# Adaptive FFN on 8 cores: three LoRA products and the bound of w8 moved into unit 11, their additions ahead of its output

## The chip, the cores and the metric

The kernel runs on the 8 cores of one Trainium2 chip, each core on its own 4 of the 32 samples. The metric is the time of one execution in microseconds of the device, that of the slowest core.

## The reference

A grouped 1-D convolution with a conditioning term, then a linear layer with four LoRA experts mixed by a softmax router, added to the input:

```python
h = conv1d(x, weight, 9 taps, padding 4, 4 groups) + (c @ c_weight.T)[:, :, None] + bias   # x: (32, 128, 2048)
y = einsum('bth,oh->bto', h, W_base) + b_base                                             # W_base: (2048, 2048)
z = einsum('bth,erh->bter', h, lora_A[active])                                            # 4 experts, rank 8
contribs = einsum('bter,eor->bteo', z, lora_B[active]) * 2.0
alpha = softmax(log(domain_prior[active] + 1e-12) + h @ router_W.T + router_b, over the 4 experts)
out = x + y + einsum('bteo,bte->bto', contribs, alpha)
```

## The kernel before

Each float32 operand is split into two float16 halves, "high" and "low", after scaling by a power of two; a product is the sum of high by high, low by high and high by low. The scale comes from a bound: sums of absolute values on ScalarE (`sum_w`), a maximum over 32 rows on VectorE (`spread_w`), a product with a matrix of ones on TensorE (`bound`, line 1021, one column) that spreads it over all rows, and a few instructions of one column on VectorE (`scale_w`, lines 632 and 636). ScalarE then makes the high halves of a block (`high_w`, line 495), VectorE the low ones (`low_w`, line 718), two of each for a block of W.

W has 16 blocks of 128 output rows. A **unit** is one block times the hidden rows h of some samples: units 0 to 9 are blocks 0 to 4 with samples 0 and 1, then with samples 2 and 3; units 10 to 19 are blocks 5 to 14 with all 4 samples (512 columns); units 20 and 21 are the halves of block 15. A unit has three parts on TensorE: part 0 and part 1 take the high and the low half of W by high h (lines 1115 and 1119, 16 matmuls each), part 2 takes high W by low h (line 1134, 16 matmuls). They add up in the PSUM bank Y[u % 2]. `leave(u)` on VectorE (line 734, one instruction for a sample) adds the result to the residual `xres`; unit u waits for `y_free`, that is for `leave(u - 2)`.

The LoRA part needs z of all hidden rows, whose products ride along in units 7 and 8. VectorE makes logits and softmax, `scale_z` cuts z into halves, TensorE turns it (`turn`, line 1156) behind unit 10, ScalarE copies it out (`copy_zT`, line 536). A **LoRA product** `lora(b)` is then one matmul for a block (line 1144) into slot b % 3 of the PSUM tensor C; from the fourth on it waits with `l_free` until `add_lora(b - 3)` on VectorE (line 748, four instructions) has added the slot to `xres`. `LORA_AFTER` says behind which block which products stand: 0 to 2 in `first_loras`, behind unit 11 (block 6); 3 to 5 right behind them; 6 to 8 behind unit 12 (block 7); then one a block.

The order on every engine is written out by hand, and each engine takes its instructions in that order. In each later unit, `bound` of the block two ahead stands behind the eighth matmul. The sync engine's queue holds all loads and stores in one order: a store of a block waits for its `leave` and its `add_lora`, the reload of its place in `xres` for the store, and the load of a block of W for the low halves of the block four before. The first two pieces of the convolution run in float32 (`conv_whole`), in both kernels.

Of the kernel before, what the change touches and what calls it, by code (L numbers as in the profile page):

```python
# [68 lines left out]
def adaln_ffn(nc, xc, xr, tconv, ctx_w, cw, wt, ar, loraB, b_base, active, out):  # L69
    with ExitStack() as ctx:  # L70
# [184 lines left out]
        def sums_of(key):  # L255
            first, n = COLUMNS[key]
            bank_ = Z if B_BANK[key] == "Z" else E_
            return bank_[:, COL - NBOUND + first:COL - NBOUND + first + n]
# [9 lines left out]
        def w_half(ap, half):  # L268
            return ap[:, half * HKB * P:(half + 1) * HKB * P]
# [4 lines left out]
        def of(ts):  # L274
            return slice(ts[0] * P, ts[1] * P)
# [346 lines left out]
        def _(dve):  # L622
# [85 lines left out]
            def scale_w(b):  # L708
                c = slice(b, b + 1)
                take(f"w{b}", wi[:, c])  # L710
                scale(ws[:, c], wi[:, c]).then_inc(w_scale, 1)
                dve.wait_ge(w_scale, b + 1)
                link(invert(wu[:, c], ws[:, c]))

            def low_w(b, half):
                dve.wait_ge(w_scale, b + 1)
                dve.wait_ge(w_hi, 2 * b + half + 1)
                nc.vector.scalar_tensor_tensor(out=w_half(W16[:, b % WS, 1, :], half), in0=w_half(raw[:, b % RAW, :], half),  # L718
                                               scalar=ws[:, b:b + 1], in1=w_half(W16[:, b % WS, 0, :], half),
                                               op0=ALU.mult, op1=ALU.subtract).then_inc(w_lo, 1)  # L720
# [3 lines left out]
            def leave(u):  # L724
                b, ts = UNITS[u]
                nc.vector.tensor_scalar(yinv[:, b, ts[0]:ts[1]], hu[:, ts[0]:ts[1]], wu[:, b:b + 1], 0.25, ALU.mult, ALU.mult).then_inc(y_undo, 1)
                dve.wait_ge(y_undo, u + 1)
                dve.wait_ge(biased, b + 1)
                dve.wait_ge(y_done, u + 1)
                if b in added:  # L730
                    dve.wait_ge(l_free, b + 1)
                for t in range(*ts):
                    cols = slice(t * P, (t + 1) * P)
                    ins = nc.vector.scalar_tensor_tensor(out=xres[:, b % NX, cols], in0=Y[u % 2][:, cols], scalar=yinv[:, b, t:t + 1],  # L734
                                                         in1=xres[:, b % NX, cols], op0=ALU.mult, op1=ALU.add)
                ins.then_inc(y_free, 1)
                left.add(b)

            def add_lora(b):
                if b == 0:  # L740
                    dve.wait_ge(z_ready, 2)
                dve.wait_ge(biased, b + 1)
                dve.wait_ge(l_done, b + 1)
                if b in left:
                    dve.wait_ge(y_free, LAST[b] + 1)
                for t in range(NT):
                    cols = slice(t * P, (t + 1) * P)
                    ins = nc.vector.scalar_tensor_tensor(out=xres[:, b % NX, cols], in0=C[:, b % 3, cols], scalar=linv[:, t:t + 1],  # L748
                                                         in1=xres[:, b % NX, cols], op0=ALU.mult, op1=ALU.add)
                ins.then_inc(l_free, 1)  # L750
                added.add(b)
# [235 lines left out]
            leave(9)  # L987
            scale_z()
            leave(10)
            leave(11)  # L990
            scale_w(8)
            add_lora(0)
            low_w(8, 0)
            add_lora(1)
            low_w(8, 1)
            add_lora(2)

            for b in range(NSPLIT + 2, NOB):

# [14 lines left out]
        def _(pe):  # L1014
            def bound(key):
                first, n = COLUMNS[key]
                pe.wait_ge(ready, R_AT[key])
                if B_PREV[key]:

                    pe.wait_ge(taken, T_AT[B_PREV[key]])  # L1020
                nc.tensor.matmul(sums_of(key), ones[:, :], q4[:, :] if key == "q" else bm[:, first:first + n],
                                 start=True, stop=True).then_inc(bounded, 1)
# [73 lines left out]
            def unit_part(u, part_, z=None, beside=None):  # L1096

                b, ts = UNITS[u]
                o = Y[u % 2][:, of(ts)]
                if part_ == 0:  # L1100
                    if u == 0:
                        pe.wait_ge(ctx_left, 1)
                        for s in range(5):
                            pe.wait_ge(h_hi[s], 1)
                    if u == NSPLIT:
                        for s in range(5, NSTEP):
                            pe.wait_ge(h_hi[s], 1)
                    if u >= 2:
                        pe.wait_ge(y_free, u - 1)
                if part_ < 2:  # L1110
                    pe.wait_ge(w_lo, 2 * b + part_ + 1)
                    for kb in range(part_ * HKB, (part_ + 1) * HKB):
                        hh = h16[:, 0, kb, ts[0]:ts[1], :].rearrange("p t c -> p (t c)")
                        w0, w1 = W16[:, b % WS, 0, kb * P:(kb + 1) * P], W16[:, b % WS, 1, kb * P:(kb + 1) * P]
                        nc.tensor.matmul(o, w0, hh, start=kb == 0, stop=False)  # L1115
                        if z:
                            next(z)
                            next(z)
                        nc.tensor.matmul(o, w1, hh, start=False, stop=False)  # L1119
                        if z:  # L1120
                            next(z)
                            next(z)
                        if beside and kb in beside:
                            beside[kb]()
                else:
                    if u == 0:
                        for s in range(5):
                            pe.wait_ge(h_lo[s], 1)
                    if u == NSPLIT:
                        for s in range(5, NSTEP):  # L1130
                            pe.wait_ge(h_lo[s], 1)
                    for kb in range(KB):
                        hl = h16[:, 1, kb, ts[0]:ts[1], :].rearrange("p t c -> p (t c)")
                        my = nc.tensor.matmul(o, W16[:, b % WS, 0, kb * P:(kb + 1) * P], hl, start=False, stop=kb == KB - 1)  # L1134
                    my.then_inc(y_done, 1)

            def unit(u, z=None, beside=None):
                for part_ in range(3):
                    unit_part(u, part_, z, beside)
# [7 lines left out]
            def first_loras():  # L1147
                pe.wait_ge(zT_ready, 1)
                pe.wait_ge(b_lo, 1)
                for l in LORA_AFTER[NSPLIT]:  # L1150
                    lora(l)

            def turn():
                pe.wait_ge(z_ready, 1)
                for t in range(NT):
                    nc.tensor.transpose(Q[:, t * P:(t + 1) * P], zcat[:, t, :], ident[:, :]).then_inc(z_turned, 1)
# [66 lines left out]
            bound("z")  # L1223
            unit_part(10, 2)
            turn()
            unit(11)
            first_loras()
            bound("w8")
            for l in LORA_AFTER[NSPLIT + 1]:
                lora(l)  # L1230
            for b in range(NSPLIT + 2, NOB):
# [55 lines left out]
```

## Time and profile before

| what | us |
|---|---|
| median of 3 runs | 244.73 (239.96 to 244.91) |
| profiled execution | 244.16 |
| its span, slowest core (core 5) | 242.3 |
| spans of the 8 cores | 237.9 to 242.3 |
| TensorE busy | 223.6 (92%) |
| VectorE busy | 143.6 (59%) |
| ScalarE busy | 111.9 (46%) |

The rows below are from core 5 where no other is named. PE is TensorE's matmul, PEld its weight load, DVE is VectorE, ACT is ScalarE. A matmul's time in a row is from its first reading to its modelled end and overlaps the next one's; what counts is the distance from start to start.

### The profile page before, as it was taken

Reading aid. Unit: us, or ns where it says so; the run is one execution under the profiler, and the core shown is the slowest. Engines: PE = TensorE matmul, PEld = TensorE weight load, DVE = VectorE, ACT = ScalarE, POOL = GpSimd, SP = SyncE. Lnnn points to the kernel's source line nnn. Section 1 sums busy time; section 2 is a strip of 40 time slices with the busy share of each in tenths; the row PEclk is TensorE's granted clock in tenths of the full one; section 3 lists DMA queues with packets and bytes.
Section 4 is the critical chain, followed back from the end, with each engine's and each line's share of the span. In section 5 each row is a group of like instructions: output and inputs, shape, how many; then the busy total and the mean of one; then the engine's idle time right before and its main releaser. Section 6 shows DMA issues by size and latency. Waiting matters only on the chain.

```text
span 242.3 us, 4144 instructions; the slowest of 8 cores (237.9 to 242.3 us)
## 1 busy us (share of the span) xinstructions
PE 223.6 (92%) x1606; PEld 147.3 (61%) x1606; DVE 143.6 (59%) x408; ACT 111.9 (46%) x132; POOL 17.0 (7%) x25
## 2 busy tenths in 40 slices
PE   2797999999996999999996399999999999999994
PEld 2586999788985889984442144444444444444584
DVE  6579989997669898261403845656382735623221
ACT  2568899998199994100001544433461713310000
POOL 4000005881000000000000000000000000000000
PEclk9999999888999799999999779889999999999999
DMA  6959997567925008700000437465534110101010
GB/s 142 303 176 284 319 277 242 183 221 227 263 65 231 0 3 276 289 3 0 0 3 1 130 87 260 141 208 216 167 136 131 46 43 1 45 3 43 0 66 23
DMA packets 9476, 31.83 MB, mean 131 GB/s; under 512 B 1360, under 2 KB 1872, under 8 KB 7312
## 3 DMA queue, kind: packets, MB, share of 16 engines
q1 hardware_dynamic: 9216, 30.47, 39.4%
q0 software_dynamic: 240, 1.09, 1.7%
q8 instruction: 13, 0.21, 0.4%
q14 instruction: 7, 0.06, 0.1%
HBM read 27.36 MB, written 4.19 MB: 130 GB/s over the span
## 4 chain that ended last, share of the span: by engine, by line
PE 87%; DVE 5%; issue 2%; DMA 2%; ACT 1%; SPq 0%; DVEq 0%; ACTq 0%
PE Y L1115 25%; PE Y L1119 24%; PE Y L1134 24%; PE C L1038 10%; PE C L1054 2%; DMA xf<-xc 2%; PE C L1144 1%; DVE xres L748 1%; PE Z L1089 1%; ACT junk L457 1%; DVE xh L681 1%; DVE xres L734 1%; DVE hs L691 1%; DVE W L718 0%; ACT W L495 0%
## 5 line engine op out<-in xcount | busy, mean ns | idle before, releaser
L1115 PE MATMUL Y<-h,W 128*128 128x256 f16 (+1 forms) x352 | 109.6, 332 | 2.4 <-issue 2.4
L1119 PE MATMUL Y<-h,W 128*128 128x256 f16 (+1 forms) x352 | 109.7, 332 | 0.0
L495 ACT ACTIVATE W<-raw,ws 128x1024 f16<-128x1024 f32 x32 | 35.6, 1140 | 59.2 <-DVE ws L636 58.7
L1134 PE MATMUL Y<-h,W 128*128 128x256 f16 (+1 forms) x352 | 60.6, 326 | 0.0
L734 DVE SCALAR_TENSOR_TENSOR xres<-Y,yinv,xres 128x128 f32<-128x128 f32 x64 | 18.6, 345 | 61.8 <-PE Y L1134 61.5
L1115 PEld LDWEIGHTS Y<-h,W 128*128 128x128 f16 x352 | 35.5, 101 | 25.4 <-issue 6.9
L1119 PEld LDWEIGHTS Y<-h,W 128*128 128x128 f16 x352 | 35.4, 100 | 21.6 <-issue 3.6
L1134 PEld LDWEIGHTS Y<-h,W 128*128 128x128 f16 x352 | 34.5, 99 | 21.9 <-issue 3.1
L718 DVE SCALAR_TENSOR_TENSOR W<-raw,ws,W 128x1024 f16<-128x1024 f32 x32 | 40.1, 1280 | 1.0 <-ACT W L495 0.9
L457 ACT ACTIVATE junk<-raw 128x2048 bf16<-128x2048 f32 x16 | 30.3, 1897 | 3.4 <-DMA raw<-wt 3.4
L1038 PE MATMUL C<-T,xh 128*128 128x256 f16 (+1 forms) x336 | 30.2, 249 | 0.8 <-DVE xh L681 0.3
L1038 PEld LDWEIGHTS C<-T,xh 128*128 128x128 f16 x336 | 26.8, 100 | 3.7 <-DVE xh L681 0.7
L748 DVE SCALAR_TENSOR_TENSOR xres<-C,linv,xres 128x128 f32<-128x128 f32 x64 | 17.6, 343 | 0.3
L1144 PE MATMUL C<-zT,B 96*128 96x512 f16 x16 | 6.0, 417 | 5.8 <-DVE xres L748 5.8
L502 ACT ACTIVATE xres<-xres,biasT 128x512 f32<-128x512 f32 x16 | 11.0, 707 | 0.0
L1089 PE MATMUL Z<-A,h 128*128 128x72 f16 x64 | 10.7, 193 | 0.0
L1091 PE MATMUL Z<-A,h 128*128 128x36 f16 x64 | 10.7, 179 | 0.0
L691 DVE SCALAR_TENSOR_TENSOR hs<-C,usc,ctxs 128x1024 f32<-128x1024 f32 (+1 forms) x9 | 10.4, 1161 | 0.0
L457 ACT ACTIVATE junk<-xf 128x1032 bf16<-128x1032 f32 (+1 forms) x8 | 8.0, 1002 | 4.8 <-DMA xf<-xc 4.6
L697 DVE TENSOR_TENSOR h<-hs,h 128x1024 f16<-128x1024 f32 (+1 forms) x9 | 9.8, 1099 | 0.0
L642 DVE STREAM_TRANSPOSE btT<-bt 128x32 f32<-128x32 f32 (+2 forms) x23 | 4.9, 214 | 8.2 <-ACT junk L457 3.9
L481 ACT ACTIVATE xh<-xf,xs 128x1032 f16<-128x1032 f32 x7 | 8.0, 1151 | 3.1 <-DVE xs L636 2.5
(128 smaller groups left out, 137.1 us busy)
## 6 DMA issues: line engine op xcount, KB each, us to landing
raw<-wt SPq DMA_DIRECT2D x16, 1024.0 KB, 7.2
xres<-xr SPq DMA_DIRECT2D x16, 256.0 KB, 4.6
out<-xres SPq DMA_DIRECT2D x15, 256.0 KB, 3.1
xf<-xc SPq DMA_DIRECT2D x7, 516.0 KB, 9.9
T<-tconv SPq DMA_DIRECT2D x2, 384.0 KB, 6.8
xf<-xc SPq DMA_DIRECT2D x2, 258.0 KB, 6.2
out<-xres SPq DMA_DIRECT2D x2, 128.0 KB, 2.8
cw_sb<-cw SPq DMA_DIRECT2D x1, 144.0 KB, 2.3
```

Source lines behind the costliest of these rows:

```text
L457: nc.scalar.activation(junk[:, 0:n], x, ACT.Abs, accum_out=col).then_inc(x_sum, 1)
L495: nc.scalar.activation(w_half(W16[:, b % WS, 0, :], half), w_half(raw[:, b % RAW, :], half), ACT.Copy, scale=ws[:, b:b + 1]).then_inc(w_hi, 1)
L502: nc.scalar.activation(xres[:, b % NX, :], xres[:, b % NX, :], ACT.Identity, bias=biasT[:, b:b + 1]).then_inc(biased, 1)
L691: nc.vector.scalar_tensor_tensor(out=h_staged(s), in0=bank(s), scalar=usc[:, xcol(s):xcol(s) + 1], in1=ctxs[:, t, gp * 64:(gp + 1) * 64].r ...
L718: nc.vector.scalar_tensor_tensor(out=w_half(W16[:, b % WS, 1, :], half), in0=w_half(raw[:, b % RAW, :], half), scalar=ws[:, b:b + 1], in1= ...
L734: ins = nc.vector.scalar_tensor_tensor(out=xres[:, b % NX, cols], in0=Y[u % 2][:, cols], scalar=yinv[:, b, t:t + 1], in1=xres[:, b % NX, c ...
L748: ins = nc.vector.scalar_tensor_tensor(out=xres[:, b % NX, cols], in0=C[:, b % 3, cols], scalar=linv[:, t:t + 1], in1=xres[:, b % NX, cols ...
L1038: mm = nc.tensor.matmul(o[:, lo:hi_, :], x[:, gi, j:j + 2 * P - 1:2], T16[:, wp, g, s * P:s * P + (hi_ - lo) * CG], start=first and gi == ...
L1089: nc.tensor.matmul(zb, h16[:, 0, kb, t, :], A16[:, kb, :], start=kb == 0, stop=False)
L1115: nc.tensor.matmul(o, w0, hh, start=kb == 0, stop=False)
L1119: nc.tensor.matmul(o, w1, hh, start=False, stop=False)
L1134: my = nc.tensor.matmul(o, W16[:, b % WS, 0, kb * P:(kb + 1) * P], hl, start=False, stop=kb == KB - 1)
```

## The change

Two places in the written order. On TensorE the three products of `first_loras` and the bound of w8 go from behind unit 11 into it, behind its part 0, the bound first. On VectorE the scale of w8, the first three additions and the two low halves of block 8 go ahead of the output of unit 11, and the three additions now stand in a row ahead of the low halves.

```diff
             scale_z()
             leave(10)
-            leave(11)
             scale_w(8)
             add_lora(0)
+            add_lora(1)
+            add_lora(2)
             low_w(8, 0)
-            add_lora(1)
             low_w(8, 1)
-            add_lora(2)
+            leave(11)
...
             unit_part(10, 2)
             turn()
-            unit(11)
+            unit_part(11, 0)
+            bound("w8")
             first_loras()
-            bound("w8")
+            unit_part(11, 1)
+            unit_part(11, 2)
             for l in LORA_AFTER[NSPLIT + 1]:
                 lora(l)
```

TensorE inside unit 11, at the end of its part 0 (Y is the unit's bank, E_ the bank of the bounds, C that of the LoRA products):

```order
 L1115 MATMUL Y<-h,W 128x512
 L1119 MATMUL Y<-h,W 128x512
+L1021 MATMUL E_<-bm,ones 128x1
+L1144 MATMUL C<-zT,B 128x512 x3
 L1115 MATMUL Y<-h,W 128x512
 L1119 MATMUL Y<-h,W 128x512
```

The bound of w8 and products 0 to 2 now stand behind the sixteenth matmul of unit 11.

TensorE between the last part of unit 11 and the first matmuls of unit 12:

```order
 L1134 MATMUL Y<-h,W 128x512 x16
 L1144 MATMUL C<-zT,B 128x512 x3
-L1021 MATMUL E_<-bm,ones 128x1
-L1144 MATMUL C<-zT,B 128x512 x3
 L1115 MATMUL Y<-h,W 128x512
 L1119 MATMUL Y<-h,W 128x512
```

Of two triples and a bound, one triple is left there, products 3 to 5.

VectorE from the output of unit 10 (bank Y0) on, in the kernel before (wi, ws and wu are the scale of w8, W16<-raw its low halves, xres<-C an addition):

```order
L734 SCALAR_TENSOR_TENSOR xres<-Y0,yinv,xres 128x128 x4
L726 TENSOR_SCALAR yinv<-hu,wu 128x4
L734 SCALAR_TENSOR_TENSOR xres<-Y1,yinv,xres 128x128 x4
L632 TENSOR_SCALAR wi<-E_ 128x1
L636 TENSOR_SCALAR ws<-wi 128x1
L632 TENSOR_SCALAR wu<-ws 128x1
L748 SCALAR_TENSOR_TENSOR xres<-C,linv,xres 128x128 x4
L718 SCALAR_TENSOR_TENSOR W16<-raw,ws,W16 128x1024
L748 SCALAR_TENSOR_TENSOR xres<-C,linv,xres 128x128 x4
L718 SCALAR_TENSOR_TENSOR W16<-raw,ws,W16 128x1024
L748 SCALAR_TENSOR_TENSOR xres<-C,linv,xres 128x128 x4
```

and in the changed kernel:

```order
L734 SCALAR_TENSOR_TENSOR xres<-Y0,yinv,xres 128x128 x4
L632 TENSOR_SCALAR wi<-E_ 128x1
L636 TENSOR_SCALAR ws<-wi 128x1
L632 TENSOR_SCALAR wu<-ws 128x1
L748 SCALAR_TENSOR_TENSOR xres<-C,linv,xres 128x128 x12
L718 SCALAR_TENSOR_TENSOR W16<-raw,ws,W16 128x1024 x2
L726 TENSOR_SCALAR yinv<-hu,wu 128x4
L734 SCALAR_TENSOR_TENSOR xres<-Y1,yinv,xres 128x128 x4
```

The output of unit 11 (bank Y1) went from the second place to the last.

## Rows read from the trace of the kernel before

**Rows 1.** Head of the page, and the chain that ended last

```profile
span 242.3 us, 4144 instructions; the slowest of 8 cores (237.9 to 242.3 us)
...
PE 87%; DVE 5%; issue 2%; DMA 2%; ACT 1%; SPq 0%; DVEq 0%; ACTq 0%
```

**Rows 2.** Waits of TensorE: who, for whom, us in total, times, longest

```profile
PE C L1144 <- DVE xres L748: 5.8, 3, 2.3
```

**Rows 3.** Timeline of TensorE: start, us, instruction, [idle before <- what ended it]

```profile
120.28 0.38 PE L1115 MATMUL Y<-h,W 128*128 128x512 f16 x1
...
130.63 0.81 PE L1144 MATMUL C<-zT,B 96*128 96x512 f16 x3
131.28 0.17 PE L1021 MATMUL E_<-bm,ones 128*128 128x1 bf16 x1
...
138.21 0.61 PE L1144 MATMUL C<-zT,B 96*128 96x512 f16 x1 [1.70 <-DVE xres L748]
138.61 0.63 PE L1115 MATMUL Y<-h,W 128*128 128x512 f16 x1
...
142.90 0.40 PE L1115 MATMUL Y<-h,W 128*128 128x512 f16 x1
143.14 0.38 PE L1119 MATMUL Y<-h,W 128*128 128x512 f16 x1
```

**Rows 4.** Timeline of VectorE, 120 to 138 us

```profile
120.35 1.13 DVE L734 SCALAR_TENSOR_TENSOR xres<-Y,yinv,xres 128x128 f32<-128x128 f32 x4 [1.61 <-PE Y L1134]
...
130.94 1.13 DVE L734 SCALAR_TENSOR_TENSOR xres<-Y,yinv,xres 128x128 f32<-128x128 f32 x4 [9.32 <-PE Y L1134]
...
132.56 1.12 DVE L748 SCALAR_TENSOR_TENSOR xres<-C,linv,xres 128x128 f32<-128x128 f32 x4
133.60 1.28 DVE L718 SCALAR_TENSOR_TENSOR W<-raw,ws,W 128x1024 f16<-128x1024 f32 x1
...
137.03 1.12 DVE L748 SCALAR_TENSOR_TENSOR xres<-C,linv,xres 128x128 f32<-128x128 f32 x4
```

**Rows 5.** Windows: the passage, units 12, 13, 14; length, busy (count), clock, DMA

```profile
130.63:138.61 7.98, 2.14 (x9) 0.66 (x7) 7.09 (x21) 4.08 (x4) 0.00 (x0) 0.84 0.32 84
138.61:151.39 12.78, 12.78 (x50) 5.34 (x49) 6.49 (x20) 5.30 (x6) 0.00 (x0) 0.81 0.53 174
151.39:164.81 13.42, 13.42 (x54) 5.57 (x52) 7.62 (x24) 4.69 (x5) 0.00 (x0) 0.81 0.61 195
164.81:175.45 10.64, 10.64 (x52) 4.83 (x50) 5.58 (x16) 4.69 (x5) 0.00 (x0) 1.00 0.51 166
```

**Rows 6.** Timelines of ScalarE and VectorE: what the moved work needs

```profile
120.47 0.58 ACT L536 COPY zT<-C 96x512 f16<-96x512 f16 x1 [13.38 <-PE C L1156]
132.35 2.19 ACT L495 ACTIVATE W<-raw,ws 128x1024 f16<-128x1024 f32 x2 [11.29 <-DVE ws L636]
...
92.41 3.67 DVE L718 SCALAR_TENSOR_TENSOR W<-raw,ws,W 128x1024 f16<-128x1024 f32 x3
```

**Rows 7.** Timeline of VectorE in unit 12

```profile
142.28 0.16 DVE L632 TENSOR_SCALAR wi<-E_ 128x1 int32<-128x1 int32 x1 [4.12 <-PE E_ L1021]
...
142.84 3.19 DVE L748 SCALAR_TENSOR_TENSOR xres<-C,linv,xres 128x128 f32<-128x128 f32 x12
145.95 2.47 DVE L718 SCALAR_TENSOR_TENSOR W<-raw,ws,W 128x1024 f16<-128x1024 f32 x2
```

**Rows 8.** Windows: passage and unit 12 of core 7, then unit 12 of core 3

```profile
128.38:136.35 7.97, 2.21 (x8) 0.67 (x7) 7.09 (x21) 4.08 (x4) 0.00 (x0) 0.75 0.27 95
136.35:148.12 11.77, 11.77 (x50) 5.07 (x49) 6.49 (x20) 5.31 (x6) 0.00 (x0) 0.88 0.57 181
...
135.35:148.76 13.41, 13.41 (x50) 5.49 (x49) 6.49 (x20) 5.31 (x6) 0.00 (x0) 0.77 0.57 158
```

**Rows 9.** Windows: two long stretches, columns as in rows 5

```profile
84.00:126.00 42.00, 42.00 (x411) 30.90 (x410) 20.63 (x58) 11.03 (x12) 0.00 (x0) 1.00 0.23 83
171.00:235.00 64.00, 64.00 (x330) 31.79 (x329) 27.89 (x87) 16.67 (x19) 0.00 (x0) 1.00 0.19 62
```

## The prediction

> **What bounds the kernel now.** I read the page first: the span of the slowest core (core 5) is 242.3 us, and the chain of work that ended last is TensorE for 87% of it [rows 1]. So a change is worth what it does to TensorE's line of work. Next, TensorE's own waits: the longest is that of the LoRA products (line 1144) for VectorE's additions (line 748), 5.8 us in three pieces [rows 2]. Then TensorE's timeline around them. Unit 11 starts at 120.28 and ends at 130.63; the first three LoRA products follow, then the bound of w8 at 131.28, and then products 3 to 5 come one by one, the last at 138.21 after 1.70 us of idleness; unit 12 starts at 138.61 [rows 3]. Last, VectorE beside it: it stands idle for 9.32 us until unit 11 is done, and only then does the output of unit 11, the scale of w8, one addition, one low half of W, the second addition, the other low half and the third addition, one after another, from 130.94 to 138.2 [rows 4]. TensorE can't overwrite the three PSUM slots of C before each addition has read its slot. The 7 us are a serial passage on VectorE that TensorE looks at.
>
> The passage costs a second time. After it the granted clock is at the lower of the two levels: the first 10 matmuls of unit 12 take 138.61 to 142.90, 0.43 us for 512 columns, which is 1.2 GHz, and only from 142.90 to 143.14 is the distance near the 0.22 us of 2.4 GHz again [rows 3]; unit 12 takes 12.78 us at a mean granted clock of 0.81, while unit 14 with its one LoRA product takes 10.64 us at 1.00 [rows 5].
>
> **What the change does, part by part.** On TensorE nothing is added or removed; three LoRA products (one triple) and one bound move from behind unit 11 to behind its first third. A LoRA product in a row of three costs (131.28 - 130.63) / 3 = 0.217 us, a matmul of the unit (130.63 - 120.28) / 48 = 0.216 us [rows 3]. Unit 14 with bound and without its LoRA product is 10.64 - 0.22 = 10.42 us [rows 5].
>
> Where the moved triple now stands: 16 matmuls after 120.28, at 123.73. It waits for the turned z (a copy on ScalarE, 120.47 to 121.05) [rows 6], so 2.7 us are to spare; the low half of B is made on VectorE ahead of the row at 92.41 [rows 6]. The bound of w8 needs VectorE's maximum of that block's sums, which stands in VectorE's order ahead of the same row. Neither waits. Inside unit 11 they add 0.65 + 0.03 = 0.68 us, and unit 11 ends at 131.31.
>
> VectorE from 123.9: scale of w8 0.56 us, three additions in a row 3.11 us, two low halves 2.47 us (142.28 to 142.84, to 145.95, to 148.42, the same pieces one block later) [rows 7]. That is 124.5, 127.6 and 130.0. The low halves need ScalarE's two high halves, 2.19 us from the scale on [rows 6], done at about 126.6, before the additions end. The output of unit 11, moved behind them, waits for unit 11 itself at 131.3, so VectorE still has 1.3 us to spare, and it ends at 132.7. Queued behind it is the scale of w9, whose bound TensorE makes 8 matmuls into unit 12, at 133.7: 1 us to spare.
>
> Who waits for the moved output: unit 13, which writes the same PSUM bank, at about 143.0 (10 us to spare), and the store of block 6, which stands behind several loads in the sync engine's queue. Unit 12 needs the output of unit 10, done at 121.5 [rows 4], and block 7 of W, done at 96.1 [rows 6].
>
> LoRA products 3 to 5 now stand behind unit 11 at 131.31. Their slots are free at 127.6, so 3.7 us to spare, and they go at 0.65 us for the three. **The sum on core 5**, from the end of unit 11's matmuls before (130.63) to the products behind unit 12 (151.39), 20.76 us: now 0.68 for what moved into unit 11, 0.65 for products 3 to 5, 10.42 for unit 12 at full clock, in all 11.75 us. The gain is 20.76 - 11.75 = **9.0 us**, of which 7.98 - 1.33 = 6.65 us are the passage and 12.78 - 10.42 = 2.36 us the lowered clock [rows 5]. Behind it TensorE is busy without a gap today (10.64 of 10.64 us in unit 14, 64.00 of 64.00 us from 171 to 235) [rows 5, 9], so the end moves by the same.
>
> Other queues: stores of blocks 0 to 2, which wait for the additions, and the reload of their places are released some 8 to 10 us earlier, and the load of block 12 of W about 7 us earlier (the low halves of w8 end at 130.0 instead of 137.0). Block 12 so loses some 2 us of its lead, and TensorE first reads it in unit 17, 50 us later. The first reloaded residual, block 8, is needed by the ninth addition, in unit 13, over 10 us after its release. I cost these at nothing.
>
> The other cores bound the term of the clock. The passage is 7.97 or 7.98 us on each; unit 12 takes 11.77 us on core 7 and 13.41 us on core 3 [rows 8]. That makes the gain 11.77 + 7.97 - 11.75 = 8.0 us at the least and 13.41 + 7.98 - 11.75 = 9.6 us at the most. I take core 5's, since that core sets the time.
>
> **What may take it back.** The granted clock also shows 0.81, in spells: unit 13 on core 5 takes 13.42 us at 0.81, which is 13.42 - 10.64 - 0.43 (two LoRA products more) = 2.35 us above a unit at 1.00 [rows 5]. The sum leaves such spells as long as they are. But today TensorE rests for most of 7 us, and afterwards it doesn't. For a spell that doesn't grow speak 42 us and 64 us of TensorE busy without a gap, at 1.00 [rows 9]. Against it: the regained stretch also carries the stores and loads that are moved into it, and the spell in unit 13 stands where the transfers are dense (share 0.61, against 0.19 to 0.23 in the long stretches at 1.00) [rows 5, 9].
> The Trainium skill (TensorE: Matmul & The Clock Gate, section "Seeing it yourself") speaks against the change here: a peak-current limiter takes a die whose cores run dense matmuls to 13/16 of the clock and holds it while the load lasts. The 0.81 of unit 13 agrees with its level; the 64 us at 1.00 under full load don't agree with its holding. By that rule the regained time would be given back in the units that follow, and the sum would be that of the third rival below.
>
> **The rivals.** (1) Part of the clock's term is not won: either a unit more falls into a spell at 0.81 (2.35 us), or the half clock of unit 12 has another cause than the rest before it (2.36 us). Both leave 6.65 us: 244.16 - 6.65 = 237.5. For it speak the spells in the busy stretch; against them that unit 12, right behind the rest, is the one with the lowered clock on cores 3, 5 and 7 alike (0.77, 0.81, 0.88) [rows 5, 8]. (2) The wait comes back elsewhere: VectorE's row from scale to low halves ends late, so that products 3 to 5 or the scale of w9 wait. The margin before products 3 to 5 is 3.7 us; being 8 us late would make TensorE rest for 4.3 us, and with the 2.36 us of the lowered clock 235.2 would become 241.9, no difference that counts. Against it: all its pieces are timed, in the same order, in unit 12 [rows 7]. That the change doesn't do what it says would be this too. (3) **Slower**: without the rest the granted clock falls to 0.81 in unit 12 and stays there. Eight whole units (12 to 19) at 2.35 us each, less the one that is at 0.81 already, are 16.5 us; the two half units, with half the columns, add 2.35 us together. That is 235.2 + 18.8 = 254. It decides from 9.0 / 2.35 = 3.8 units more at 0.81, where the gain is gone, and 2% slower comes with 5.9. The 64 us at 1.00 speak against it.
>
> **How the numbers follow.** The profiled execution took 244.16 us, 1.86 more than its span, and lies 0.57 us below the median of the three runs (244.73) and 4.2 above the lowest (239.96). The forecast is 244.16 - 9.0 = **235.2 us**, at 77%; rival 1 13%, rival 2 6%, rival 3 4%. The range goes down to the lowest run shown less the sum, 239.96 - 9.0 = 230.9, and up to the highest run less the passage alone, 244.91 - 6.65 = 238.3; rivals 2 and 3 stay out. A measurement of this kernel tells about 2% (4.9 us) from no change. The forecast and rival 1 lie beyond it, 90%, of which I take 3 off for the scatter of the runs: faster 0.87, same 0.09, slower 0.04.
>
> **What the profile after would show.** TensorE's wait for the additions on line 1144 gone from the list of waits; products 3 to 5 as one row of three at about 0.65 us; the first matmul of unit 12 some 1.3 us after unit 11's old end; unit 12 at 10.4 to 10.7 us with a granted clock near 1.00; no row at half clock between unit 9 and the end; VectorE idle for some 2.5 us before the bound of w8 and about 1 us before the output of unit 11. I am wrong if unit 12 still takes above 12 us, if the units from 12 on show 0.81 for longer than today, or if TensorE waits in unit 11 for the turned z.

## The result and the profile after

| | before | changed |
|---|---|---|
| median of 10 runs, us | 244.69 | 233.72 |
| lowest to highest, us | 239.96 to 246.38 | 233.11 to 236.58 |
| profiled execution and its span, us | 244.16, 242.3 (core 5) | 234.42, 232.5 (core 7) |

The ratio is 0.9652, interval 0.9591 to 0.9713: 8.5 us of 244.69, between 7.0 and 10.0. The medians lie further apart (11.0 us), because the ratio compares fast runs alone, and six of the ten runs before, like the profiled one, lie more than 1.5% above the fastest.

The changed kernel's page, head and the chain that ended last, for [rows 1]:

```profile
span 232.5 us, 4144 instructions; the slowest of 8 cores (228.5 to 232.5 us)
...
PE 84%; DVE 6%; issue 3%; DMA 3%; ACT 2%; SPq 1%; DVEq 0%; ACTq 0%
```

TensorE's waits, longest first, for [rows 2]. The LoRA products (line 1144) are no longer in the list; the two longest that are left end before 10 us:

```profile
PE E_ L1021 <- DVE bm L795: 4.0, 1, 4.0
PE E_ L1021 <- DVE bm L643: 1.2, 1, 1.2
```

TensorE's timeline on core 7, for [rows 3]: unit 11 from its first matmul, the moved bound and triple, part 2, products 3 to 5 in one row, and the first two matmuls of unit 12, 0.22 us apart. No row has an idle time before it:

```profile
119.23 0.38 PE L1115 MATMUL Y<-h,W 128*128 128x512 f16 x1
...
122.68 0.17 PE L1021 MATMUL E_<-bm,ones 128*128 128x1 bf16 x1
122.71 0.81 PE L1144 MATMUL C<-zT,B 96*128 96x512 f16 x3
...
126.81 3.62 PE L1134 MATMUL Y<-h,W 128*128 128x512 f16 x16
130.26 0.81 PE L1144 MATMUL C<-zT,B 96*128 96x512 f16 x3
130.91 0.38 PE L1115 MATMUL Y<-h,W 128*128 128x512 f16 x1
131.13 0.38 PE L1119 MATMUL Y<-h,W 128*128 128x512 f16 x1
```

VectorE beside it, for [rows 4]: the output of unit 10, the scale of w8 (after 2.46 us of idleness), three additions, two low halves, the output of unit 11 (after 1.24 us), the scale of w9 (after 1.16 us):

```profile
119.30 1.13 DVE L734 SCALAR_TENSOR_TENSOR xres<-Y,yinv,xres 128x128 f32<-128x128 f32 x4 [1.60 <-PE Y L1134]
122.89 0.16 DVE L632 TENSOR_SCALAR wi<-E_ 128x1 int32<-128x1 int32 x1 [2.46 <-PE E_ L1021]
...
123.48 3.32 DVE L748 SCALAR_TENSOR_TENSOR xres<-C,linv,xres 128x128 f32<-128x128 f32 x12
126.72 2.47 DVE L718 SCALAR_TENSOR_TENSOR W<-raw,ws,W 128x1024 f16<-128x1024 f32 x2
...
130.56 1.12 DVE L734 SCALAR_TENSOR_TENSOR xres<-Y,yinv,xres 128x128 f32<-128x128 f32 x4 [1.24 <-PE Y L1134]
132.85 0.16 DVE L632 TENSOR_SCALAR wi<-E_ 128x1 int32<-128x1 int32 x1 [1.16 <-PE E_ L1021]
```

Windows of unit 11 with the moved work, unit 12, the triple behind it with unit 13, product 9 with unit 14, and two long stretches, for [rows 5, 9]:

```profile
119.22:130.26 11.04, 11.04 (x56) 5.01 (x53) 7.40 (x22) 4.66 (x5) 0.00 (x0) 1.00 0.25 73
130.91:141.89 10.98, 10.98 (x50) 4.85 (x49) 7.26 (x24) 5.30 (x6) 0.00 (x0) 0.94 0.59 191
141.89:155.03 13.14, 13.14 (x54) 5.51 (x53) 7.61 (x24) 4.69 (x5) 0.00 (x0) 0.83 0.60 188
155.03:165.63 10.60, 10.60 (x51) 4.81 (x50) 5.58 (x16) 4.69 (x5) 0.00 (x0) 1.00 0.32 116
84.00:132.00 48.00, 48.00 (x436) 33.06 (x434) 25.81 (x72) 11.87 (x13) 0.00 (x0) 1.00 0.29 91
156.00:228.00 72.00, 72.00 (x381) 36.67 (x379) 32.32 (x98) 20.29 (x22) 0.00 (x0) 1.00 0.19 67
```

Unit 11 is longer by the 0.69 us moved into it (11.04 against 130.63 - 120.28 = 10.35), the passage is 0.65 us instead of 7.98. Unit 12 took 10.98 us on this core, which took 11.77 for it before [rows 8]; on the eight cores it took 10.76 to 11.31 us, before 11.77 to 13.41. TensorE is busy in every one of these stretches from end to end.

### The profile page after: what moved, and what is told of

It is laid out like the page before. It is cut to its first block, busy times and chain, and to the rows that moved or that the text cites. A ratio compares the mean times of both kernels' runs of the same rounds, so it can differ in the third digit from the quotient of the medians.

```text
span 232.5 us, 4144 instructions; the slowest of 8 cores (228.5 to 232.5 us)
## 1 busy us (share of the span) xinstructions
PE 221.6 (95%) x1606; PEld 147.4 (63%) x1606; DVE 143.8 (62%) x408; ACT 112.1 (48%) x132; POOL 13.4 (6%) x25
## 4 chain that ended last, share of the span: by engine, by line
PE 84%; DVE 6%; issue 3%; DMA 3%; ACT 2%; SPq 1%; DVEq 0%; ACTq 0%
PE Y L1134 24%; PE Y L1115 24%; PE Y L1119 24%; PE C L1038 7%; DMA T<-tconv 3%; PE C L1054 2%; DVE W L718 2%; PE C L1144 2%; ACT junk L457 1%; PE Z L1089 1%; DVE xh L681 1%; DVE hs L691 1%; ACT W L495 0%; PE Z L1091 0%; DVE T L701 0%
## 5 line engine op out<-in xcount | busy, mean ns | idle before, releaser
L691 DVE SCALAR_TENSOR_TENSOR hs<-C,usc,ctxs 128x1024 f32<-128x1024 f32 (+1 forms) x9 | 10.4, 1162 | 0.6 <-PE C L1038 0.5
L1089 PE MATMUL Z<-A,h 128*128 128x72 f16 x64 | 10.7, 193 | 0.0
L1091 PE MATMUL Z<-A,h 128*128 128x36 f16 x64 | 10.7, 179 | 0.0
L485 ACT CAST h<-hs 128x1024 f16<-128x1024 f32 (+1 forms) x9 | 8.5, 947 | 2.2 <-DVE hs L691 1.9
L681 DVE SCALAR_TENSOR_TENSOR xh<-xf,xs,xh 128x1032 f16<-128x1032 f32 x7 | 8.9, 1289 | 0.1
```

Source lines behind the costliest of these rows:

```text
L681: nc.vector.scalar_tensor_tensor(out=slots(xh[:, 1], XH, s), in0=slots(xf, XF, s), scalar=xs[:, xcol(s):xcol(s) + 1], in1=slots(xh[:, 0], ...
L691: nc.vector.scalar_tensor_tensor(out=h_staged(s), in0=bank(s), scalar=usc[:, xcol(s):xcol(s) + 1], in1=ctxs[:, t, gp * 64:(gp + 1) * 64].r ...
L1089: nc.tensor.matmul(zb, h16[:, 0, kb, t, :], A16[:, kb, :], start=kb == 0, stop=False)
```

## The experiments

The theory: the gain is the passage (VectorE's serial row behind unit 11, 6.65 us) and the half clock that TensorE's rest in it leaves behind (2 to 2.4 us), and both halves of the change are needed. Rivals: one half alone carries it; the lowered clock has another cause; the earlier transfers are part of it. The runs were made on two chips, called B and C here, the first four on B, the last four (the filled kernel again, the changed kernel again, and its two variants in the last section) on C, each with the kernel before beside them. The chip of the forecast and the result is called A; the record doesn't name it, and that it is another is inferred from the clock: the cores' mean granted clock for the kernel before is 0.944 to 0.961 in the profiled execution on A and mostly 0.985 on B and C, where 0.81 is rarely seen. The kernel before takes 234.78 us at the least on B and 235.14 on C. Beside each ratio stands the median of the spans of all cores in all runs, called core spans, which one late core doesn't move: 232.3 us for the kernel before on B, 232.7 us on C.

### TensorE's half alone

```diff
-            unit(11)
-            first_loras()
-            bound("w8")
+            unit_part(11, 0)
+            bound("w8")
+            first_loras()
+            unit_part(11, 1)
+            unit_part(11, 2)
```

> TensorE's half of the change alone: bound of w8 and products 0 to 2 inside unit 11, VectorE in the order of before (output of unit 11 first). Theory (the passage is VectorE's serial row behind the output of unit 11): the additions still start only when unit 11 is done, so products 3 to 5 wait as before, about 7 us with the three idle stretches of 2.3, 1.9 and 1.7 us, and unit 12 is at half clock at its start; unit 11 ends 0.68 us later. Ratio to before 1.00 to 1.005. Rival (the place of the products on TensorE is what counts): the whole gain, ratio 0.965.

Ratio 1.0024 (0.9987 to 1.0062), core spans 233.4 against 232.3. TensorE's longest wait, and VectorE's row, which still begins with the output of unit 11, 10 us idle before it:

```profile
PE C L1144 <- DVE xres L748: 6.4, 3, 2.9
```

```profile
125.78 1.13 DVE L734 SCALAR_TENSOR_TENSOR xres<-Y,yinv,xres 128x128 f32<-128x128 f32 x4 [10.00 <-PE Y L1134]
...
127.40 1.12 DVE L748 SCALAR_TENSOR_TENSOR xres<-C,linv,xres 128x128 f32<-128x128 f32 x4
```

Products 0 to 2 being ready some 7 us earlier changes nothing while VectorE's order has the output of unit 11 first. The half clock stays too: unit 12 took 11.61 to 12.27 us on the eight cores, where 10.39 is a unit at full clock on this chip. So TensorE's half alone doesn't carry the change.

### VectorE's half alone

```diff
-            leave(11)
             scale_w(8)
             add_lora(0)
-            low_w(8, 0)
             add_lora(1)
-            low_w(8, 1)
             add_lora(2)
+            low_w(8, 0)
+            low_w(8, 1)
+            leave(11)
```

> VectorE's half of the change alone: scale, three additions and low halves of w8 ahead of the output of unit 11, TensorE in the order of before. Theory: the bound of w8 is still made behind unit 11 and products 0 to 2, so VectorE starts its row there; out of the passage fall the output of unit 11 (1.04 us) and the two low halves (2.4 us), less the bound's delay of some 0.5: unit 12 starts 2.9 us earlier than before. If the shorter rest (idle stretches of about 1.9, 0.8 and 0.8 us) still lowers the clock, the gain is 2.9 us, ratio 0.988; if not, 2.9 + 2.4 = 5.3 us, ratio 0.978. Rival (VectorE's order alone carries the change): ratio 0.965.

Ratio 0.988 (0.9827 to 0.9933), core spans 229.2 against 232.3, so 3.1 us: a third of the change. TensorE on core 7, where the passage is 123.15 to 128.40, 5.25 us instead of 7.98:

```profile
123.15 0.81 PE L1144 MATMUL C<-zT,B 96*128 96x512 f16 x3
...
125.93 0.39 PE L1144 MATMUL C<-zT,B 96*128 96x512 f16 x1 [1.97 <-DVE xres L748]
126.96 0.39 PE L1144 MATMUL C<-zT,B 96*128 96x512 f16 x1 [0.64 <-DVE xres L748]
128.00 0.61 PE L1144 MATMUL C<-zT,B 96*128 96x512 f16 x1 [0.64 <-DVE xres L748]
128.40 0.63 PE L1115 MATMUL Y<-h,W 128*128 128x512 f16 x1
128.82 0.63 PE L1119 MATMUL Y<-h,W 128*128 128x512 f16 x1
```

Unit 12 there, and on core 0:

```profile
128.40:141.60 13.20, 13.20 (x50) 5.48 (x49) 9.68 (x27) 5.41 (x8) 0.00 (x0) 0.78 0.64 199
...
128.65:140.05 11.40, 11.40 (x50) 4.98 (x49) 9.60 (x27) 5.40 (x8) 0.00 (x0) 0.91 0.60 147
```

The passage became 2.7 to 2.9 us shorter, as worked out, but the clock was lowered all the same, on all eight cores: unit 12 took 11.39 to 13.20 us. So the first branch of the expectation held, and VectorE's half alone leaves the clock's price standing.

### TensorE kept busy in the passage of the kernel before

```diff
+            def fill(n):
+                for kb in range(n):
+                    nc.tensor.matmul(Z[:, :], ident[:, :], h16[:, 0, kb, :, :].rearrange("p t c -> p (t c)"), start=True, stop=True)
...
-            for l in LORA_AFTER[NSPLIT + 1]:
+            for l, n in zip(LORA_AFTER[NSPLIT + 1], (10, 8, 8)):
+                fill(n)
                 lora(l)
```

> The kernel before, with 10, 8 and 8 matmuls of 512 columns added ahead of products 3, 4 and 5, into a PSUM bank that nobody reads any more: the wait for VectorE stays, but TensorE is busy in it. Theory (the lowered clock of unit 12 comes from TensorE's rest): no row at half clock, unit 12 takes about 10.4 us instead of 12.8, unit 12 starts where it did; 2.4 us faster, ratio 0.990. Rival (the clock is lowered for another reason): unit 12 as before, ratio 1.00, or above it if the added matmuls reach past the waits.

Core 3, the added matmuls (line 1149) between the products:

```profile
125.60 2.32 PE L1149 MATMUL Z<-h,ident 128*128 128x512 f16 x10
128.02 0.39 PE L1144 MATMUL C<-zT,B 96*128 96x512 f16 x1
128.25 1.89 PE L1149 MATMUL Z<-h,ident 128*128 128x512 f16 x8
130.26 0.39 PE L1144 MATMUL C<-zT,B 96*128 96x512 f16 x1
```

The passage and unit 12 of that core:

```profile
124.92:132.72 7.80, 7.46 (x35) 2.95 (x34) 7.10 (x21) 4.09 (x4) 0.00 (x0) 1.00 0.30 82
132.72:143.10 10.38, 10.38 (x50) 4.70 (x49) 6.49 (x20) 5.31 (x6) 0.00 (x0) 1.00 0.50 137
```

The passage is 7.80 us, nearly as long as before (7.98), the granted clock is 1.00 throughout, and unit 12 takes 10.38 or 10.39 us on all eight cores. The ratio, 0.9957 (0.991 to 1.0004), just fails to show it, so the kernel was run again:

> The kernel before with TensorE kept busy in the passage, as in the run with 10, 8 and 8 added matmuls, once more to narrow its interval. Theory: unit 12 at 10.4 us, ratio to before 0.990. Rival (the added matmuls cost elsewhere what they win in unit 12): 0.996 or more.

Ratio 0.9953 (0.9905 to 1.0001). The interval stays where it was, so by the ratio alone the gain isn't shown; the core spans say 230.7 against 232.3 and 230.6 against 232.7, 1.6 and 2.1 us. What is shown is the mechanism: with the same wait for VectorE and no rest of TensorE, there is no half clock, and unit 12 takes 10.38 or 10.39 us on the eight cores of this execution too. By the core spans its price is an estimated 2 us on these chips rather than 2.36, the 0.2 us shorter passage included.

### The moved triple behind part 1

```diff
             unit_part(11, 0)
+            unit_part(11, 1)
             bound("w8")
             first_loras()
-            unit_part(11, 1)
             unit_part(11, 2)
```

> The changed kernel with the bound of w8 and products 0 to 2 behind part 1 of unit 11 instead of part 0, 16 matmuls or 3.45 us later. Theory (3.7 us to spare before products 3 to 5, counted from the third addition): no wait of TensorE above 0.3 us, the time of the changed kernel, ratio 0.963 to 0.968; the output of unit 11 follows the low halves at once, some 2 us after unit 11 ended. Rival (the margin is not there): TensorE waits again for the additions, each us late costs a us and a rest costs clock, ratio 0.975 or more.

Ratio 0.9604 (0.9543 to 0.9666), core spans 224.1 against 232.3. VectorE on core 2: the additions end at 125.26, the low halves at 127.6, and the output of unit 11 follows with no idle time before it:

```profile
121.94 3.32 DVE L748 SCALAR_TENSOR_TENSOR xres<-C,linv,xres 128x128 f32<-128x128 f32 x12
125.17 2.47 DVE L718 SCALAR_TENSOR_TENSOR W<-raw,ws,W 128x1024 f16<-128x1024 f32 x2
...
127.82 1.13 DVE L734 SCALAR_TENSOR_TENSOR xres<-Y,yinv,xres 128x128 f32<-128x128 f32 x4
```

TensorE has no wait there; products 3 to 5 start at 125.27. So the margin of 3.7 us is there, and this variant uses it up to a few tenths.

### The changed kernel beside its variants, stores held back, one rest put back

> The changed kernel itself, beside the two runs made from it. Theory: unit 12 at 10.4 us plus what spells at 0.81 add, the three products behind unit 11 without a wait, ratio to before 0.960 to 0.968, the same as with the moved triple behind part 1.

Ratio 0.9678 (0.9568 to 0.9789), core spans 224.2 against 232.7, 8.5 us. No wait for line 1144. The profiled core's span of 227.9 us holds another wait, of 2.1 us and "issue" by the list of waits, at 76.7 us, far from the change; the other seven cores took 223.1 to 225.1.

```diff
+            sp.wait_ge(y_free, 12)
             for b in range(3):
                 store(b)
```

> The changed kernel with one more wait in the sync engine's queue: the stores of blocks 0 to 2 and the reloads behind them start only when the output of unit 11 is out, some 7 us later than the additions allow. Theory (the transfers that the change pulls forward are worth nothing): the ratio of the changed kernel run beside it, 0.960 to 0.968, no wait of TensorE behind unit 11. Rival (the earlier transfers are part of the gain, or collide less): slower than the changed kernel by 1 us or more.

Ratio 0.965 (0.9587 to 0.9712), core spans 224.2, the same as the changed kernel. The windows of 119 to 126 and of 126 to 134 us on core 6, with the DMA share at 0.00 and 0.26; core 6 of the changed kernel, 1.9 us ahead, had 0.36 and 0.68 over the same stages (117.12 to 124.12 and 124.12 to 132.12 us):

```profile
119.00:126.00 7.00, 7.00 (x34) 3.21 (x33) 5.86 (x16) 3.97 (x4) 0.00 (x0) 1.00 0.00 1
126.00:134.00 8.00, 8.00 (x40) 3.64 (x38) 6.55 (x21) 4.34 (x5) 0.00 (x0) 1.00 0.26 98
```

On this chip, where 0.81 is hardly seen, the transfers that the change pulls forward gain and cost nothing that the core spans show.

```diff
+            pe.wait_ge(y_free, 12)
             for l in LORA_AFTER[NSPLIT + 1]:
                 lora(l)
```

> The changed kernel with one rest put back: products 3 to 5 also wait for the output of unit 11, so TensorE stands for about 1.3 to 1.5 us behind unit 11 and nowhere else. Theory (the passage and the clock are separate terms): 1.4 us slower than the changed kernel if a single rest of that size leaves the clock alone, unit 12 at 10.4 us; if it lowers the clock as the shorter rests of 2.0, 0.6 and 0.6 us did, another 1.0 to 2.8 us, unit 12 at 11.4 to 13.2 us.

Ratio 0.9712 (0.9687 to 0.9737), core spans 225.6 against the changed kernel's 224.2: 1.4 us. Products 3 to 5 on core 3, and unit 12:

```profile
126.52 0.82 PE L1144 MATMUL C<-zT,B 96*128 96x512 f16 x3 [1.32 <-DVE xres L734]
```

```profile
127.17:137.57 10.40, 10.40 (x51) 4.69 (x50) 6.49 (x20) 5.31 (x6) 0.00 (x0) 1.00 0.68 199
```

A rest of 1.32 us costs its own length and nothing of the clock.

## Why the prediction came out as it did

The forecast was 235.2 us in a range of 230.9 to 238.3; the median is 233.72 and the gain by the ratio 8.5 us where the sum said 9.0. The mechanism came as forecast; the term of the clock was too large, and the sign forecast for unit 12 was missed.

- **The passage** (6.65 us): unit 11 longer by 0.69 (forecast 0.68), products 3 to 5 in 0.65. 7.98 - 0.69 - 0.65 = 6.64. This term is right, and the two halves alone, worth 0 and 3.1 us, show that it takes both.
- **The clock's term** (2.36 us): the half clock is gone, and the filled passage shows (on B and C) that TensorE's rest caused it. The size was core 5's. On A unit 12 became 0.8 to 2.4 us shorter on the eight cores, 1.7 in the middle, what spells at 0.81 take of it included, and on B and C the price is 1.6 to 2.1 us by the core spans. With 6.64 that makes 8.2 to 8.7, beside the measured 8.5, so this term was somewhat too large.
- **VectorE's margins**: idle times of 2.46, 1.24 and 1.16 us where about 2.5, 1.3 and 1 were forecast; the variant behind part 1 uses 3.45 of the 3.7 us and loses nothing.
- **The transfers**: costed at nothing, and worth nothing when held back on C. Whether on A they help to bring the spell at 0.81 into unit 12 (next point) isn't shown.
- **The spells at 0.81**: the sum left them as long as they were. Over stretches of 3 us from 126 to 228 us with a granted clock of 0.8 to 1, the time times (1 - clock) adds up to 2.9 to 3.5 us on the cores before and 2.6 to 3.1 us after, on A. Still, the expected sign in the profile came only in part: unit 12 took 10.76 to 11.31 us on the eight cores, above the 10.4 to 10.7 named, because on each of them the clock was at 1.00 for its first 6 us or more and a spell at 0.81 began before its end; on B and C it took 10.38 to 10.40 us wherever the clock stayed at 1.00.
- **The third rival**: a clock held at 0.81 once TensorE no longer rests did not come: the trace has 72 us without a gap at 1.00 behind the spell. The rule of the Trainium skill (TensorE: Matmul & The Clock Gate, section "Seeing it yourself") that the limiter holds the clock at 13/16 while the load lasts is met in this trace in its level, 0.81, and not in its holding. It isn't ruled out in general: on B one execution each of the kernel before, of TensorE's half and of the filled kernel took 274.04, 273.59 and 272.99 us, with two cores of a die at a mean granted clock of 0.81 to 0.82 over spans of 270 to 272 us. No execution of the changed kernel on record shows this.
- **The point itself** lies 1.5 us above the median, because the sum was set against an execution 4.2 us above the lowest run; it should have leaned towards that run. Core 5's span also holds a wait that the change doesn't touch:

```profile
78.10 0.37 PE L1115 MATMUL Y<-h,W 128*128 128x256 f16 x1 [2.15 <-issue]
```

The 16 matmuls from there take 3.37 us, those behind them run at 0.11 us each (1.75 us for 16), so some 3.8 us of that span belong to this wait. Core 7 of the changed kernel has no such wait; that it stood in one profile and not in the other is chance, as the changed kernel has it on one core on C. It doesn't explain the long execution, though, as core 6 without it took 241.8 us. Against the lowest run the same sum gives 230.9 us, 2.8 below the median; nothing shown said which execution stands for the kernel, so that the point lies within 1.5 us is partly luck.

## What to carry to other kernels

When TensorE waits for a row of VectorE instructions, ask which of them needs TensorE's last product: here only the output of unit 11 did, and it stood first, so everything behind it waited for no reason of its own. Moving it last needs the inputs of the others to be made earlier on TensorE too; each move alone gave 0 and 3.1 of 8.5 us. Price such a wait with the clock that comes after it, about 2 us here, and look for that price again when a wait is only shortened: with VectorE's half alone it stayed.

## What the runs showed of the hardware

In these runs the price of the clock doesn't follow the length of the rests. With rests of 2.94, 1.85 and 1.62 us (TensorE's half alone) unit 12 took 11.61 to 12.27 us on the eight cores; with rests of 1.97, 0.64 and 0.42 to 0.65 us (VectorE's half alone) it took 11.39 to 13.20 us, 1.0 to 2.8 us above full clock; one rest of 1.32 us cost none. Matmuls whose result nobody reads, put into the rests, kept the clock at 1.00.

The spells at 0.81 cost each core an estimated 3 us behind unit 11 on A and 0 to 0.8 us on C with the same changed kernel (time times (1 - clock), as above): its median was 233.72 us on A and 229.63 us on C.
